# Last stores of a three-hop graph kernel: cut between tiles 9 and 10, one 32-row group for each of three engines

**Profiler page.** One profiled execution on the slowest core, in us unless ns is written; L12 is line 12 of the kernel. 1 busy time (PEld: TensorE's weight loads), 2 busy tenths in 40 slices (PEclk: granted clock), 3 DMA queues, 4 the chain that ended last, 5 costly groups with the idle time before them and its releaser, 6 DMA issues.

```text
span 64.8 us, 1314 instructions
## 1 busy us (share of the span) xinstructions
PE 58.3 (90%) x452; PEld 53.9 (83%) x452; DVE 51.0 (79%) x116; ACT 37.2 (57%) x75; POOL 22.8 (35%) x46
## 2 busy tenths in 40 slices
PE   2999999999999999999999999999999999999000
PEld 0335897999899999999999999999999999899000
DVE  3750949999999799999776968399978788878930
ACT  0620068485888958888923999289956861221200
POOL 4703002900221122221250102877403557646630
PEclk9999999999999999999999999999999999999995
DMA  0799999999999999100000000000000000330704
GB/s 0 238 267 294 326 364 322 373 373 333 332 379 373 374 372 340 36 0 10 0 5 0 0 0 0 0 0 0 10 0 0 0 0 4 77 81 0 172 15 95
DMA packets 9403, 9.01 MB, mean 139 GB/s; under 512 B 1128, under 2 KB 9364, under 8 KB 9396
## 3 DMA queue, kind: packets, MB, share of 16 engines
q1 hardware_dynamic: 4596, 4.51, 22.4%
q10 hardware_dynamic: 4544, 4.20, 20.7%
q0 software_dynamic: 256, 0.21, 1.1%
HBM read 8.22 MB, written 0.69 MB: 138 GB/s over the span
## 4 chain that ended last, share of the span: by engine, by line
PE 58%; DVE 22%; ACT 7%; issue 5%; POOL 2%; POOLq 1%
PE bank L606 46%; PE bank L557 7%; DVE a_turned L412 5%; DVE stats L484 4%; ACT std L366 4%; DVE y_sb L479 3%; DVE moments L488 3%; DVE a_turned L416 2%; DVE rstd L459 2%; PE bank L566 2%; ACT a_t L301 2%; PE bank L592 2%; PE bank L573 2%; DVE v_even L422 1%; POOL y_sb L289 1%
## 5 line engine op out<-in xcount | busy, mean ns | idle before, releaser
L606 PE MATMUL bank<-v_even,a_t 128*128 128x256 f32 x242 | 31.9, 286 | 0.4 <-ACT a_t L307 0.3
L606 PEld LDWEIGHTS bank<-v_even,a_t 128*128 128x128 f32 x242 | 29.8, 191 | 1.2 <-ACT a_t L307 0.5
L606 PE MATMUL bank<-v_odd,a_t 128*128 128x256 f32 x121 | 16.6, 285 | 0.0
L606 PEld LDWEIGHTS bank<-v_odd,a_t 128*128 128x128 f32 x121 | 15.3, 192 | 0.0
L416 DVE STREAM_TRANSPOSE a_turned<-a_nat 128x1408 f32<-128x1408 f32 x9 | 14.6, 1625 | 0.4 <-DMA a_nat<-in_adj_dram 0.4
L301 ACT ACTIVATE a_t<-a_turned 128x1408 fp32r<-128x1408 f32 x9 | 12.4, 1381 | 3.5 <-DVE a_turned L416 3.5
L285 POOL TENSOR_TENSOR v_odd<-u_sb,v_odd 128x128 fp32r<-128x128 f32 x11 | 5.1, 462 | 17.9 <-ACT v_odd L349 17.9
L440 DVE TENSOR_REDUCE u_sb<-bank 128x128 f32<-128x256 f32 x22 | 8.5, 407 | 3.5 <-PE bank L606 3.5
L289 POOL TENSOR_SCALAR y_sb<-y_sb,moments,rstd 128x128 f32<-128x128 f32 x9 | 7.1, 794 | 6.6 <-DVE rstd L459 6.6
L314 ACT ACTIVATE low_out<-a_nat 128x704 bf16<-128x704 uint16 x12 | 9.4, 782 | 0.2
L445 DVE TENSOR_REDUCE low_sum<-a_nat 128x1 f32<-128x704 uint16 x10 | 8.4, 876 | 0.0
(11 more groups left out here) (37 smaller groups left out, 39.4 us busy)
## 6 DMA issues: line engine op xcount, KB each, us to landing
a_nat<-in_adj_dram SPq DMA_DIRECT2D x18, 176.0 KB, 8.8
a_nat<-in_adj_dram ACTq DMA_DIRECT2D x9, 176.0 KB, 8.2
a_nat<-in_adj_dram ACTq DMA_DIRECT2D x9, 149.0 KB, 9.4
a_nat<-in_adj_dram SPq DMA_DIRECT2D x4, 132.0 KB, 11.3
x_sb<-in_x_dram SPq DMA_DIRECT2D x2, 176.0 KB, 3.3
a_nat<-in_adj_dram ACTq DMA_DIRECT2D x2, 132.0 KB, 7.5
out_dram<-y_sb SPq DMA_DIRECT2D x4, 64.0 KB, 1.7
out_dram<-y_sb ACTq DMA_DIRECT2D x4, 64.0 KB, 1.9
```

The source lines that it names most:

```text
L606: mm = nc.tensor.matmul(ps, a_t[:, t, s, :], v[p][:, s, :, :].rearrange("p h f -> p (h f)"), start=(p == 2 and s == 0), stop=(s == T - 1), ...
```

**Old kernel.**

| what | us |
|---|---|
| time, median of 3 (lowest to highest) | 66.77 (66.55 to 66.85) |
| the profiled execution, its own time | 66.58 |
| its span | 64.8 |
| busy in the span: PE / DVE / ACT / POOL | 58.3 / 51.0 / 37.2 / 22.8 |
| GpSimd's issue of corner_out (16 KB, 32 pieces of 512 B) | 0.60, from 60.73 |
| GpSimd's issue of rest_out (5 KB, 10 pieces) | 0.54, from 61.86 |
| SyncE's two issues in the last cut | 0.43 and 0.32, in either order |
| ScalarE's one issue in the last cut | 0.38, from 62.33 |

**Task.**

```python
def _layernorm(x, axis=-1, eps=1e-05):
    m = jnp.mean(x, axis=axis, keepdims=True)
    v = jnp.var(x, axis=axis, keepdims=True)
    return (x - m) / jnp.sqrt(v + eps)

    A2 = A @ A
    A3 = A2 @ A
    f1 = A @ x @ W1
    f2 = A2 @ x @ W2
    f3 = A3 @ x @ W3
    return (f1 + f2 + f3) / 3.0
    x = _layernorm(x + _L0_gnn_ref(x, adj, L0_gnn_W1, L0_gnn_W2, L0_gnn_W3), axis=-1)
```

**Patch.** The last cut becomes two: tiles 8 and 9 (late_out), issued when tile 9 is scaled, and tile 10 (last_out), issued when tile 10 is. Groups 0, 1 and 2 go to SyncE, ScalarE and GpSimd, one each. GpSimd keeps the corner; rest_out moves from GpSimd to SyncE, between its two stores.

```diff
-        CUTS = (0, 4, 8)
+        CUTS = (0, 4, 8, T - 1)
-        last_out = [rows_out(g, CUTS[2], T) for g in range(G - 1)]
+        late_out = [rows_out(g, CUTS[2], CUTS[3]) for g in range(G - 1)]
+        last_out = [rows_out(g, CUTS[3], T) for g in range(G - 1)]
-        hw_outs = len(first_out) + len(middle_out) + len(last_out)
-        pool_outs = 2
+        pool_outs = 3
+        hw_outs = len(first_out) + len(middle_out) + len(late_out) + len(last_out) + 2 - pool_outs
...
             sp.wait_ge(y_ready, T - 2)
+            sp.wait_ge(y_last, 1)
+            sp.dma_start(*late_out[0]).then_inc(hw_out_done, 16)
+            sp.dma_start(*rest_out).then_inc(hw_out_done, 16)
             sp.wait_ge(y_last, 2)
-            for dst, src in last_out[:G - 2]:
-                sp.dma_start(dst, src).then_inc(hw_out_done, 16)
+            sp.dma_start(*last_out[0]).then_inc(hw_out_done, 16)
...
             pool.wait_ge(y_ready, TF)
             pool.dma_start(*corner_out).then_inc(pool_out_done, 16)
+            pool.wait_ge(y_ready, T - 2)
             pool.wait_ge(y_last, 1)
-            pool.dma_start(*rest_out).then_inc(pool_out_done, 16)
+            pool.dma_start(*late_out[2]).then_inc(pool_out_done, 16)
+            pool.wait_ge(y_last, 2)
+            pool.dma_start(*last_out[2]).then_inc(pool_out_done, 16)
...
             act.wait_ge(y_ready, T - 2)
+            act.wait_ge(y_last, 1)
+            act.dma_start(*late_out[1]).then_inc(hw_out_done, 16)
             act.wait_ge(y_last, 2)
-            act.dma_start(*last_out[G - 2]).then_inc(hw_out_done, 16)
+            act.dma_start(*last_out[1]).then_inc(hw_out_done, 16)
```

More of the change, by code:

```diff
@@ L195, in gnn_resnorm @@
             a_rest.append((a_nat[g * Q:g * Q + REST, TF, G - 1, 0:w], adj[N - REST:N, g * SPAN:g * SPAN + w]))
-        CUTS = (0, 4, 8)
-        assert CUTS[-1] == T - 3 and TF == T - 2
+        CUTS = (0, 4, 8, T - 1)
+        assert CUTS[2] == T - 3 and TF == T - 2
         def rows_out(g, a, b):
@@ L259, in _ @@
                 sp.wait_ge(pool_out_done, 16 * pool_outs)
-                for dst, src in first_out + middle_out + last_out + [corner_out, rest_out]:
+                for dst, src in first_out + middle_out + late_out + last_out + [corner_out, rest_out]:
                     sp.dma_start(dst, src).then_inc(hw_out_done, 16)
```

**Forecast.** Bound by the last small chain and the stores after it: SyncE's and ScalarE's earlier landings alone would give back 0.28, but GpSimd's last lands at 64.55, 0.1 later than now, taking 66.77 to 66.9 us; range 66.35 to 67.5.

**Outcome.** The kernel now needs 2.0% more time.

The kernel after takes 68.03 us (median of 4, 67.73 to 68.29), the kernel before 66.67 (median of 4): 2.0% slower, ratio 1.020 with a 95% interval of 1.015 to 1.025. The profiled execution took 67.73 with a span of 65.55, against 66.58 and 64.78.

What follows compares the result with a forecast made beforehand.

Steps and rivals of the forecast that it cites:

- SyncE's last store: End of the kernel: SyncE's tile 10 store issued from about 62.46, landing 1.7 later near 64.16, against 64.44 before.
- GpSimd's last store: End of the kernel: GpSimd's 16 KB tile 10 store starts at about 62.6 and lands at 64.55, 0.1 later than now.
- one fixed time to landing: Last stores: SyncE's land 1.7 after issue; GpSimd's take 1.6 to 2.5, taken as about 1.95.
- The issues: After tile 9 is ready at 61.57: SyncE issues its late and 5 KB stores from 61.67 to 62.46, then its last.
- GpSimd's path: GpSimd, third group: wakeup for tile 9 at 61.86, one issue of 0.68, tile 10's store from 62.6, landing at 64.55.
- the 2.5 of the corner: GpSimd's 16 KB store: if 2.5 is its true price, landing at 65.1, end 0.65 later, 67.4.
- The direction: Whole kernel: slower 0.42, within 0.5% 0.38, faster by over 0.5% 0.2.

**Why the prediction was wrong.**

The forecast was 66.9 (66.35 to 67.5) and the time was 68.03. The step that failed is SyncE's last store. The forecast had it issued 0.22 after tile 10 is scaled and landed 1.7 after that, so 1.92 after tile 10, earlier than the last landing of before (2.14), and let GpSimd's last store end the kernel at 2.31. SyncE's was issued 0.83 after tile 10 and landed 2.36 after that, at 3.18. What the change cost came from three places.

1. **The main cause, and the largest of the three terms: one share of SyncE's last store came out behind an instruction packet of 8 KB and landed 0.55 behind all others.** Each of these stores leaves 16 increments in the trace, one for each of its shares, and has landed when the last one has. The packet comes about 1.8 us after tile 10 is scaled, follows VectorE's flag test, and lasts 0.38 to 0.87. In the kernel before no piece of a store waited for it and the last landing came 2.14 after tile 10. In the changed kernel one share came out 0.43 later than the rest, just at the packet's end, and landed at 3.18, the others by 2.63. Making VectorE's test 0.37 later moved the packet from 1.84 to 2.15 and the last landing from 3.18 to 2.75, and the cost of the change fell from 2.0% to 1.4% (intervals 1.5 to 2.5 and 0.5 to 2.2, so the time alone does not prove it). With the last cut alone changed and every engine keeping its groups, the same wait moved the last landing from 3.24 to 2.60, and the cost fell from 1.4% to 0.5%. The prediction read only the engines' rows and gave a store one fixed time to landing.

   The Trainium skill, "DMA: Bandwidth & Descriptors", section "Queues, rings and completion order", says that a semaphore increment "lands only after every earlier write from that SDMA engine, across its queues". The late landing fits that rule without showing it: the held increment left at 64.30 and landed at 65.16, 0.87 later, where the last one of the kernel before took 0.34; but with VectorE's test later, and no share held, the last one took 0.89. The Trainium skill's "Runtime: NRT & Kernel Launch", section "Instruction fetch mechanics", says that a taken branch forces a fetch of instructions when its target is not in the pages that the engine holds. The trace fits it: the packet moved by 0.31 and 0.39 when VectorE's test, a compare and branch, moved by 0.37; no run here separates the branch from the end of VectorE's program, which moved with it.

2. **The issues were later than forecast.** The prediction put SyncE's late store and the 10-row store from 61.67 to 62.46 and the last one right behind them, 0.22 after tile 10. Measured: the 10-row issue took 1.01, ScalarE's last 0.73, and SyncE's last began 0.83 after tile 10. All shares but the held one had landed by 2.63, half a microsecond behind the last landing of before. The 10 rows are not the cause by themselves: with the 10-row store moved to SyncE and nothing else, its issue took 0.30. With the 10-row store left out, SyncE's and ScalarE's last issues took 0.37 each, and with the cut alone SyncE's second took 0.62. What makes an issue slow stays open. In all five kernels that issue a second store from SyncE while VectorE scales tile 10, 0.22 to 0.23 before that ends, it took 0.62 to 1.01. As the second of the pair for tiles 4 to 7, with ScalarE issuing beside it, it took 0.43 in each of them; so did the second of the last pair of the kernel before, 0.45 after tile 10. The time at which it is issued and what is issued with it changed together, and no run separates them.

3. **GpSimd's path was put too early.** The prediction took the 2.5 of the corner (the 16 KB store of tile 8 in the fourth group) as a possible price of GpSimd's last store and said about 1.95 from issue to landing, at 64.55. That store started at 62.50 and landed at 64.59, 2.1 later, which looks as forecast, but by luck: tile 10 was scaled 0.26 earlier in this execution. Counted from tile 10 it landed at 2.61, where the forecast had 2.31 and the last landing of before was 2.14. So it did not set the end, but would have ended the kernel later than before even with no share of SyncE's held. The corner's own 2.5 was one late increment: in the kernel before, 15 of its 16 landed by 62.46 and the last at 63.19, after an instruction packet of 16 KB that ran from 61.13 to 62.01. Its last piece started 0.19 after that packet's end, so that it was this packet is not shown. With the 10-row store left out, the hold-up by the 8 KB packet hit GpSimd's last store instead (15 increments in by 2.20, the last at 3.16), and the time was 68.38.

A term that the prediction left out: the time outside the span. It was 1.7 to 1.9 in all executions of the kernel before, and 2.0 to 2.2 in all of the three kernels with three stores on GpSimd; with one or two it was 1.7 to 2.0. So the third goes with about 0.3 more; moving two of the three to ScalarE took it back to 1.8 to 2.0, with the time almost the same (67.96). Why was not tried.

For the profiled pair the sum is: last landing after tile 10, 3.18 − 2.14 = +1.04 (0.55 of it the held share, 0.5 the later issues); outside the span 2.18 − 1.80 = +0.38; tile 10 itself 0.26 earlier. Together 1.16, against 67.73 − 66.58 = 1.15. The direction (later, not earlier) was given the larger chance for GpSimd's sake; what ended the kernel was SyncE's store. Smaller last stores (16 KB for 48 KB) did not land faster after their issue: with the 10-row store left out SyncE's took 1.5 and ScalarE's 1.8, against 1.7 and 1.6 before. They were in at 1.79 after tile 10 because SyncE's last was issued at 0.03 and not at 0.45.

**What to carry to other kernels.**

Where a kernel ends on stores, look at the last increment of each one's semaphore and at the packets of the kind "instruction", not only at issues and medians of landings: one late share of sixteen sets the end. In the kernel before, the last increment went out 1.80 after tile 10 and no share was held. With only the 10-row store moved, in an execution where the others were out at 1.90, one share was held, and the last landing came 1.0 later (3.15 for 2.14). What one engine does at the end of its program, off every chain, can bring a packet of instructions just when the last stores go out. Here it helped to put VectorE's test 0.37 later; putting it well ahead of the stores was not tried. Cutting the last store to start part of it early pays only if the later part is not issued later for it: with two more issues on SyncE's queue, its last one began 0.91 after tile 10 and not 0.45.

**What the runs showed of the hardware that was not expected.**

- The 8 KB instruction packet at the end took 0.38 to 0.87, and a store share that came out behind it landed 1.35 to 1.50 after the packet's start, in five kernels.
- A change that leaves the median alone can still sit on an edge: with only the 10-row store moved, three of ten executions took 0.9 more than the fastest half, and the one of them that was profiled had the late increment (65.26 against 64.37). The other two were not profiled.
- The issue of one and the same 10-row store took SyncE 0.30 to 1.01; what makes the difference is open.
- One late share is common in GpSimd's corner store: in all eight kernels 15 of its 16 increments were in by 0.2 after tile 10 and the last only at 0.9 to 1.3.
